# A fourth score tile moved behind the weighting: two small-head attentions of a decoder on one core

## The chip, the cores and the metric

The kernel runs on one core of one Trainium2 chip. The metric is the device time of one launch in microseconds (us); the core has five engines that run their own instruction streams: TensorE (PE, its weight loads shown apart as PEld), VectorE (DVE), ScalarE (ACT), GpSimd (POOL) and SyncE (SP). They meet only at semaphores.

## The reference

The program is a two-layer decoder over 8 sequences of 512 positions and 256 features: in layer 0 a state-space block, a cross attention over 1024 context rows and a quantised feed-forward; in layer 1 a self attention over the 512 positions, an attention of latents, and a ternary feed-forward. The change touches the two attentions with 16 heads of 16 features each. Both compute this (the second takes queries, keys and values from one projection and adds its input):

```python
qh = _split_heads(q @ wq.T + bq, b)
kh = _split_heads(k @ wk.T + bk, b)
vh = _split_heads(v @ wv.T + bv, b)
inv_sqrt_depth = 1.0 / jnp.sqrt(jnp.float32(DEPTH))
logits = jnp.einsum('bhqd,bhkd->bhqk', qh, kh) * inv_sqrt_depth
weights = jax.nn.softmax(logits, axis=-1)
out = jnp.einsum('bhqk,bhkd->bhqd', weights, vh)
out = out.transpose(0, 2, 1, 3).reshape(b, -1, D_MODEL)
return out @ wo.T + bo
```

## The kernel before

One function, `attention`, serves both: called with tag `ca` (1024 keys) and later with tag `aa` (512 keys). The 16 heads form four groups of four. A **unit** is one sequence and one group, so there are 32 units in each call; a unit has KT **steps**, one for each 128 keys: 8 steps in `ca`, 4 in `aa`. That makes 256 and 128 steps.

In one step PE issues, in an order written out by hand at the end of its block (L1822 to L1847):

- four **score tiles** (`scores`, matmul on L1776), one per head: 128 keys by 512 queries into one bank of `s_ps`. There are three banks, taken in turn, so tile n needs the exponential of tile n-3 to have been read out (`score_bank` waits on `p_done`). The first and third tile use rows 0 to 48 of the array, the second and fourth rows 64 to 112.
- some **maximum pairs** (`max_pair`, L1769): scores the other way round, queries on the partitions, for a unit that comes later. A pair is two matmuls, one on rows 0 to 47 and one on rows 64 to 111, into one of the two buffers of `m_ps`; DVE takes the row maximum (`reduce_pair`, L1909), and PE may use the buffer again after that. `pairs_of` splits a step's pairs into `early` (behind the second tile), `late` (behind the third) and `behind` (at the step's end).
- the **weighting** of the step before (`weigh`, L1785): four heads' probabilities times values into `o_ps`. It needs all four exponentials of the step before.
- in some steps one more thing from `after`, between the early pair and the third tile: in step 0 (OUT) `project` (L1809), in step 2 (TURN) `turn` (L1794), and in step 3 of every other unit `turn_back` (L1801), which takes a turn of `s_ps` itself.

ACT computes the exponentials of the four tiles in their order (`weight`, L1871), out of `s_ps` into `pr`, and in step 1 copies out the finished unit (`keep_output`, L1860). DVE, besides the maxima, negates and transposes them once per unit (L1917, L1920), normalises the turned output (L1926, L1930) and adds the projection (L1937).

How many pairs a step has, and where, is set by these lines. In `ca` every step has two: early and late, but in steps 0 and 2 early and behind. In `aa` steps 0 and 2 have one late pair, and steps 1 and 3 have early, late and behind.

```python
PAIRS = {8: (2, 2, 2, 2, 2, 2, 2, 2), 4: (1, 3, 1, 3)}[KT]
...
if PAIRS[kt] == 1:
    return [], pairs, []
if PAIRS[kt] == 2 and kt in (OUT, TURN):
    return pairs[0:1], [], pairs[1:2]
return pairs[0:1], pairs[1:2], pairs[2:]
```

Of the kernel before, what the change touches and what calls it, by code (L numbers as in the profile page):

```python
# [1615 lines left out]
def attention(nc, io, g, semctx, tag, keys, loads, bo, bv, beside=None):  # L1616
# [22 lines left out]
    def after(unit, kt):  # L1639

        if kt == TURN and unit > 0:
            yield "turn", unit - 1
        if kt == BACK and unit > 0 and unit % 2 == 0:
            yield "back", unit // 2 - 1
        if kt == OUT and unit > GROUPS:
            yield "project", unit - GROUPS - 1

    def pairs_of(unit, kt):

        if unit == 0:  # L1650
            first = MP + FIRST + sum(PAIRS[:kt]) + sum(CATCH_UP[:kt])
            pairs = list(range(first, first + PAIRS[kt] + CATCH_UP[kt]))
            return pairs[0:1], pairs[1:2], pairs[2:]
        first = MP * (unit + 1) + AHEAD + sum(PAIRS[:kt])
        pairs = [j for j in range(first, first + PAIRS[kt]) if j < MP * UNITS]
# [5 lines that stand above are left out]
# [22 lines left out]
    with ExitStack() as ctx:  # L1683
# [31 lines left out]
        with nc.Block() as block:  # L1715
# [21 lines left out]
            def _(pe):  # L1737
                def score_bank(kind, n):

                    before, i = s_turns.before(kind, n)  # L1740
                    if before == "tile":
                        pe.wait_ge(p_done, i + 1)
                    elif before == "back":
                        pe.wait_ge(on_t_done, i + 1)
                    return s_ps[:, s_turns.bank(kind, n), :]

                def max_banks(kind, n):

                    before, i = m_turns.before(kind, n)
                    if before == "max":  # L1750
                        pe.wait_ge(m_reduced, i + 1)
                    elif before == "turn":
                        pe.wait_ge(on_done, i + 1)
                    elif before == "project":
                        pe.wait_ge(x_done, i + 1)
                    elif before == "bias":
                        pe.wait_ge(bias_step, KD + 2)
                    return m_ps[:, m_turns.bank(kind, n), :, :]

                def max_pair(j):  # L1760

                    unit, y = j // MP, j % MP
                    u, r, qt, half = unit % GROUPS, y // (NT * HALVES), y // HALVES % NT, y % HALVES
                    if y == 0:
                        pe.wait_ge(keys_loaded[u], KEY_LOADS * (unit // GROUPS + 1))
                    out = max_banks("max", j)
                    for i in range(2):
                        rows = slice(64 * i, 64 * i + STACK)
                        last = pe.matmul(out[:, i, :], qs[rows, u, r, qt:T:NT], ks[rows, u, r, half * T:(half + 1) * T],  # L1769
                                         start=True, stop=True)  # L1770
                    last.then_inc(m_ready, 1)

                def scores(unit, u, kt, h):
                    rows, r = slice(64 * (h % 2), 64 * (h % 2) + STACK + 1), h // 2
                    out = score_bank("tile", GH * (unit * KT + kt) + h)
                    pe.matmul(out, ks[rows, u, r, kt * P:(kt + 1) * P], qs[rows, u, r, :], start=True, stop=True).then_inc(s_ready, 1)  # L1776

                def weigh(unit, u, kt):

                    if kt == 0:  # L1780
                        pe.wait_ge(ot_done, unit)
                        pe.wait_ge(values_loaded[u], VALUE_LOADS * (unit // GROUPS + 1))
                    pe.wait_ge(p_done, GH * (unit * KT + kt + 1))
                    for h in range(GH):
                        last = pe.matmul(o_ps[32 * h:32 * h + 32, :], vs[:, u, kt, h, :], pr[:, 2 * (kt % 2) + h // 2, h % 2, :],  # L1785
                                         start=(kt == 0), stop=(kt == KT - 1))
                    last.then_inc(pv_done, 1)

                def turn(unit):

                    pe.wait_ge(ot_done, unit + 1)
                    out = max_banks("turn", unit)
                    for qt in range(NT):
                        last = pe.transpose(out[:, 0, qt * P:(qt + 1) * P], ot[:, qt * P:(qt + 1) * P], g.ident[:, :])  # L1794
                    last.then_inc(turned, 1)

                def turn_back(pair):
                    pe.wait_ge(on_done, 2 * pair + 2)
                    out = score_bank("back", pair)
                    for qt in range(NT):  # L1800
                        last = pe.transpose(out[:, qt * P:(qt + 1) * P], on[:, qt, :], g.ident[:, :])  # L1801
                    last.then_inc(back, 1)

                def project(n):
                    b, j = n // NT, n % NT
                    pe.wait_ge(on_t_done, KD * (b + 1))
                    out = max_banks("project", n)
                    for k in range(KD):
                        last = pe.matmul(out[:, 0, 0:D], on_t[:, b % 2, k, j * P:(j + 1) * P], w_o[:, k, :],  # L1809
                                         start=(k == 0), stop=(k == KD - 1))  # L1810
                    last.then_inc(proj_ready, 1)
# [10 lines left out]
                for unit in range(UNITS):  # L1822
                    u = unit % GROUPS
                    pe.wait_ge(shift_done, 64 * (unit + 1))
                    for kt in range(KT):
                        early, late, behind = pairs_of(unit, kt)
                        scores(unit, u, kt, 0)
                        scores(unit, u, kt, 1)
                        for j in early:
                            max_pair(j)  # L1830
                        for kind, n in after(unit, kt):
                            if kind == "turn":
                                turn(n)
                            elif kind == "back":
                                turn_back(n)
                            else:
                                project(n)
                        scores(unit, u, kt, 2)
                        for j in late:
                            max_pair(j)  # L1840
                        scores(unit, u, kt, 3)
                        if kt > 0:
                            weigh(unit, u, kt - 1)
                        elif unit > 0:
                            weigh(unit - 1, (u - 1) % GROUPS, KT - 1)
                        for j in behind:
                            max_pair(j)  # L1847
                weigh(UNITS - 1, GROUPS - 1, KT - 1)
                turn(UNITS - 1)
                turn_back(UNITS // 2 - 1)  # L1850
# [1665 lines left out]
```

## Time and profile before

| what | value |
|---|---|
| three runs, median | 5193.1 us (5183.59 to 5194.74) |
| profiled execution: span from first to last instruction | 5187.8 us |
| first and last start of a score tile, `ca` | 987.5 and 1755.4 us |
| first and last start of a score tile, `aa` | 2104.4 and 2531.0 us |
| PE / DVE / ACT / POOL busy | 93% / 70% / 57% / 51% |

The profile gives the profiled execution's span and no separate time for what lies around it; the span lies 5.3 us under the median of the runs and inside their spread. Busy shares are means over stages with different limits. A matmul's duration in the trace is that of one pipelined instruction, so starts, and not durations, tell how fast PE goes through its list.

### The profile page before, as it was taken

What the parts mean: (1) busy time and instruction counts of PE and PEld (TensorE: products, weight loads), DVE (VectorE), ACT (ScalarE), POOL (GpSimd) and SP (SyncE); (2) the same over time, 40 slices, a digit from 0 to 9 for tenths busy, and PEclk for the clock granted to TensorE, in tenths of its full rate; (3) what the DMA queues carried; (4) which work ended last, traced back from release to release, by engine and by line L of the source; (5) the groups of instructions that cost most, each with busy time, mean ns of one, the idle gap of its engine ahead of it and who ended that gap; (6) DMA issues with size and microseconds to landing.
All of it is one profiled execution on the core that took longest, in us unless ns stands there. A gap on an engine that the chain in (4) does not pass through costs nothing. (4 is left out here: it accounts for less than half of the span.)

```text
span 5187.8 us, 71148 instructions
## 1 busy us (share of the span) xinstructions
PE 4826.5 (93%) x23995; PEld 2643.1 (51%) x24010; DVE 3645.6 (70%) x6559; ACT 2944.7 (57%) x6256; POOL 2639.4 (51%) x1567
## 2 busy tenths in 40 slices
PE   6899997899999898899879999999999999999976
PEld 5555555344444487344445555555555555555533
DVE  8666666788888587788656666666676666666658
ACT  5677773477777654567534444444544444454457
POOL 5555554200000251530147878777787878777740
PEclk9999998799999999799989999999999999999989
DMA  6566667432222005432454333333334333343300
GB/s 219 194 232 239 232 231 237 133 88 71 74 74 69 12 1 184 124 92 82 155 142 98 80 95 88 88 90 85 96 80 98 86 90 90 86 97 78 90 17 29
DMA packets 344186, 576.28 MB, mean 111 GB/s; under 512 B 49120, under 2 KB 142368, under 8 KB 342800
## 3 DMA queue, kind: packets, MB, share of 16 engines
q1 hardware_dynamic: 341616, 567.53, 38.1%
q8 instruction: 193, 3.16, 0.3%
q10 hardware_dynamic: 2208, 4.20, 0.2%
q14 instruction: 169, 1.38, 0.1%
HBM read 335.54 MB, written 201.85 MB: 104 GB/s over the span
## 5 line engine op out<-in xcount | busy, mean ns | idle before, releaser
L3005 POOL TENSOR_TENSOR la_acc<-la_acc,la_pr 128x1024 f32<-128x1024 f32 x704 | 1696.6, 2410 | 491.9 <-ACT la_pr L2964 456.5
L2964 ACT ACTIVATE la_pr<-la_s_ps 128x512 f32<-128x512 f32 x1536 | 794.1, 603 | 972.4 <-PE la_s_ps L2813 970.3
L2820 PE MATMUL la_o_ps<-la_pr,lw_vf 128*64 128x512 f32 x3072 | 743.9, 605 | 0.0
L2812 PE MATMUL la_s_ps<-la_q_hl,lw_k_hh 128*128 128x512 f32 x1536 | 691.8, 450 | 1.8 <-ACT la_q_hs L2940 1.4
L1909 DVE TENSOR_REDUCE ca_mx<-ca_m_ps 128x2 f32<-128x1024 f32 x512 | 600.7, 1217 | 118.5 <-PE ca_m_ps L1769 118.5
L1871 ACT ACTIVATE ca_pr<-ca_s_ps 128x512 f32<-128x512 f32 x1024 | 542.0, 600 | 205.4 <-PE ca_s_ps L1776 202.1
L3026 DVE TENSOR_REDUCE la_mx<-la_m_ps 128x2 f32<-128x1024 f32 x384 | 462.9, 1205 | 212.0 <-PE la_m_ps L2795 203.8
L2813 PE MATMUL la_s_ps<-la_q_hs,lw_k_l 65*128 65x512 f32 x1536 | 608.3, 396 | 0.0
L3026 DVE TENSOR_REDUCE la_mx<-la_misc 128x2 f32<-128x1024 f32 x384 | 465.8, 1213 | 1.3 <-PE la_misc L2795 1.3
L2812 PEld LDWEIGHTS la_s_ps<-la_q_hl,lw_k_hh 128*128 128x128 f32 x1536 | 290.0, 189 | 243.2 <-ACT la_pr L2964 103.8
L2820 PEld LDWEIGHTS la_o_ps<-la_pr,lw_vf 128*64 128x64 f32 x3072 | 186.3, 136 | 346.4 <-issue 227.8
L1909 DVE TENSOR_REDUCE aa_mx<-aa_m_ps 128x2 f32<-128x1024 f32 x256 | 306.2, 1215 | 70.5 <-PE aa_m_ps L1769 67.3
L1871 ACT ACTIVATE aa_pr<-aa_s_ps 128x512 f32<-128x512 f32 x512 | 275.3, 602 | 121.7 <-PE aa_s_ps L1776 121.7
L1776 PE MATMUL ca_s_ps<-cl_qs,cl_ks 49*128 49x512 f32 x1024 | 324.9, 465 | 9.5 <-ACT ca_pr L1871 6.3
L2813 PEld LDWEIGHTS la_s_ps<-la_q_hs,lw_k_l 65*128 65x128 f32 x1536 | 292.3, 190 | 36.6
L3038 DVE RECIPROCAL la_rden<-la_den 128x128 f32<-128x128 f32 x256 | 241.1, 944 | 88.7 <-ACT la_den L2950 88.7
L2363 POOL MEMSET ff_zeros<- 128x4 f32 x1 | 0.1, 102 | 595.8 <-POOLq L3402 595.8
L3050 DVE TENSOR_TENSOR g_x<-g_x,la_misc 128x512 f32<-128x512 f32 x128 | 88.1, 688 | 302.0 <-PE la_misc L2839 302.0
L1769 PE MATMUL ca_m_ps<-cl_ks,cl_qs 48*128 48x512 f32 x1024 | 253.9, 492 | 41.2 <-DVE ca_mx L1909 35.3
L1785 PE MATMUL ca_o_ps<-ca_pr,cl_vs 128*32 128x512 f32 x2048 | 276.2, 612 | 0.0
L3021 DVE TENSOR_TENSOR la_q_hl<-la_misc,la_q_hl 64x512 fp32r<-64x512 f32 x128 | 88.1, 689 | 242.5 <-ACT la_q_hl L2930 240.4
L1776 PEld LDWEIGHTS ca_s_ps<-cl_qs,cl_ks 49*128 49x128 f32 x1024 | 135.5, 190 | 233.5 <-ACT ca_pr L1871 190.1
(414 smaller groups left out, 8980.3 us busy)
## 6 DMA issues: line engine op xcount, KB each, us to landing
lw_k_hh<-scratch_k_high SPq DMA_DIRECT2D x128, 512.0 KB, 6.5
scratch_k_high<-sc_k_high SPq DMA_DIRECT2D x128, 256.0 KB, 2.6
scratch_k_low<-sc_k_low SPq DMA_DIRECT2D x128, 256.0 KB, 2.8
lw_w_parts<-scratch_w_parts SPq DMA_DIRECT2D x64, 512.0 KB, 6.1
lw_k_l<-scratch_k_low SPq DMA_DIRECT2D x64, 512.0 KB, 8.4
lw_vf<-scratch_xv SPq DMA_DIRECT2D x64, 512.0 KB, 4.1
cl_ks<-scratch_k_rows SPq DMA_DIRECT2D x384, 64.0 KB, 2.8
scratch_vaug<-sc_v SPq DMA_DIRECT2D x16, 1024.0 KB, 4.4
```

Of the source, the lines that this page charges most:

```text
L1769: last = pe.matmul(out[:, i, :], qs[rows, u, r, qt:T:NT], ks[rows, u, r, half * T:(half + 1) * T], start=True, stop=True)
L1776: pe.matmul(out, ks[rows, u, r, kt * P:(kt + 1) * P], qs[rows, u, r, :], start=True, stop=True).then_inc(s_ready, 1)
L1785: last = pe.matmul(o_ps[32 * h:32 * h + 32, :], vs[:, u, kt, h, :], pr[:, 2 * (kt % 2) + h // 2, h % 2, :], start=(kt == 0), stop=(kt == K ...
L1871: act.activation(pr[:, 2 * (kt % 2) + h // 2, h % 2, :], s_ps[:, s_turns.bank("tile", n), :], ACT.Exp, scale=scale).then_inc(p_done, 1)
L1909: dve.tensor_reduce(mx[:, unit % 2, qt, r:GH:2, half], m_ps[:, m_turns.bank("max", j), :, :], AX.X, ALU.max).then_inc(m_reduced, 1)
L2812: pe.matmul(s_ps[:, bank, :], k_hh[:, par, h, keys], q_hl[:, par, h, :], start=True, stop=False)
L2813: pe.matmul(s_ps[:, bank, :], k_l1[:, par, h, keys], q_hs[:, par, h, :], start=False, stop=True).then_inc(s_ready, 1)
L2820: last = pe.matmul(o_ps[XD * h:XD * h + XD, :], vf[:, par, st, XD * h:XD * h + XD], pr[:, st % LAG, h, :], start=(st == 0), stop=(st == XT ...
L2964: act.activation(pr[:, st % LAG, h, :], s_ps[:, (2 * st + h) % 3, :], ACT.Exp, scale=scale).then_inc(p_done, 1)
L3005: pool.tensor_tensor(total, total, exps, ALU.add).then_inc(acc_done, 1)
L3026: dve.tensor_reduce(mx[:, qt, :, c], pair_banks(i)[:, :, :], AX.X, ALU.max).then_inc(m_reduced, 1)
L3038: dve.reciprocal(rden[:, part], den[:, part]).then_inc(rden_done, 1)
```

## The change

In every step of both attentions the fourth score tile is issued after the weighting and after the pairs of the kind `behind`, no longer ahead of them. Nothing else moves, and no instruction is added or removed. ACT, DVE, POOL and SP keep their order; the banks are handed out in the same order too, since `s_turns` and `m_turns` count tiles and pairs apart and each kind keeps its sequence.

```diff
                         scores(unit, u, kt, 2)
                         for j in late:
                             max_pair(j)
-                        scores(unit, u, kt, 3)
                         if kt > 0:
                             weigh(unit, u, kt - 1)
                         elif unit > 0:
                             weigh(unit - 1, (u - 1) % GROUPS, KT - 1)
                         for j in behind:
                             max_pair(j)
+                        scores(unit, u, kt, 3)
```

On PE, in a `ca` step with an early and a late pair (steps 1 and 3 to 7; the cut begins at a step's first tiles), the order before was the following. `ca_s_ps` are score tiles, `ca_m_ps` maximum pairs, `ca_o_ps` the weighting (whose four matmuls the trace shows as eight, and the projection's two as four).

```order
L1776 MATMUL ca_s_ps<-cl_qs,cl_ks 128x512 x2
L1769 MATMUL ca_m_ps<-cl_ks,cl_qs 128x512 x2
L1776 MATMUL ca_s_ps<-cl_qs,cl_ks 128x512
L1769 MATMUL ca_m_ps<-cl_ks,cl_qs 128x512 x2
L1776 MATMUL ca_s_ps<-cl_qs,cl_ks 128x512
L1785 MATMUL ca_o_ps<-ca_pr,cl_vs 32x512 x4
```

And now, from the same kind of place; the first row is the fourth tile of the step before and the first two of this one.

```order
L1776 MATMUL ca_s_ps<-cl_qs,cl_ks 128x512 x3
L1769 MATMUL ca_m_ps<-cl_ks,cl_qs 128x512 x2
L1776 MATMUL ca_s_ps<-cl_qs,cl_ks 128x512
L1769 MATMUL ca_m_ps<-cl_ks,cl_qs 128x512 x2
L1785 MATMUL ca_o_ps<-ca_pr,cl_vs 32x512 x4
L1776 MATMUL ca_s_ps<-cl_qs,cl_ks 128x512 x3
```

The weighting now stands between the late pair and the fourth tile, and the fourth tile runs straight into the next step's first two.

On PE, in step 0 of a `ca` unit (with `project`, L1809) the order before was this, up to the third tile of step 1.

```order
L1776 MATMUL ca_s_ps<-cl_qs,cl_ks 128x512 x2
L1769 MATMUL ca_m_ps<-cl_ks,cl_qs 128x512 x2
L1809 MATMUL ca_m_ps<-cl_w_o,ca_on_t 128x256 x2
L1776 MATMUL ca_s_ps<-cl_qs,cl_ks 128x512 x2
L1785 MATMUL ca_o_ps<-ca_pr,cl_vs 32x512 x4
L1769 MATMUL ca_m_ps<-cl_ks,cl_qs 128x512 x2
L1776 MATMUL ca_s_ps<-cl_qs,cl_ks 128x512 x2
L1769 MATMUL ca_m_ps<-cl_ks,cl_qs 128x512 x2
L1776 MATMUL ca_s_ps<-cl_qs,cl_ks 128x512
```

And now:

```order
L1776 MATMUL ca_s_ps<-cl_qs,cl_ks 128x512 x3
L1769 MATMUL ca_m_ps<-cl_ks,cl_qs 128x512 x2
L1809 MATMUL ca_m_ps<-cl_w_o,ca_on_t 128x256 x2
L1776 MATMUL ca_s_ps<-cl_qs,cl_ks 128x512
L1785 MATMUL ca_o_ps<-ca_pr,cl_vs 32x512 x4
L1769 MATMUL ca_m_ps<-cl_ks,cl_qs 128x512 x2
L1776 MATMUL ca_s_ps<-cl_qs,cl_ks 128x512 x3
L1769 MATMUL ca_m_ps<-cl_ks,cl_qs 128x512 x2
```

The third and fourth tile stood together behind the projection; now the third stands alone there, and the fourth behind the step's second pair, next to the tiles of step 1.

## Rows read from the trace of the kernel before

**Rows 1.** The page's first line.

```profile
span 5187.8 us, 71148 instructions
```

**Rows 2.** Score tiles of each attention: count, duration in ns, first and last start.

```profile
L1776 PE MATMUL ca_s_ps<-cl_qs,cl_ks x1024: 386/497/793, 987.5 to 1755.4; 49*128 49x512 f32 x171
L1776 PE MATMUL aa_s_ps<-al_qs,al_ks x512: 386/493/793, 2104.4 to 2531.0; 49*128 49x512 f32 x171
```

**Rows 3.** Who waited for whom, 1000 to 1750 us: us, times, longest.

```profile
ACT ca_pr L1871 <- PE ca_s_ps L1776: 194.9, 322, 2.5
...
PEld ca_s_ps L1776 <- ACT ca_pr L1871: 185.5, 345, 0.9
```

**Rows 4.** Timeline of PE, one `ca` step: start, us, engine, line, operation, count.

```profile
1317.01 0.50 PE L1776 MATMUL ca_s_ps<-cl_qs,cl_ks 49*128 49x512 f32 x2
1317.35 0.76 PE L1769 MATMUL ca_m_ps<-cl_ks,cl_qs 48*128 48x512 f32 x3
1317.59 0.40 PE L1776 MATMUL ca_s_ps<-cl_qs,cl_ks 49*128 49x512 f32 x1
1317.83 0.40 PE L1769 MATMUL ca_m_ps<-cl_ks,cl_qs 48*128 48x512 f32 x1
1318.25 0.50 PE L1776 MATMUL ca_s_ps<-cl_qs,cl_ks 49*128 49x512 f32 x1
1318.68 1.07 PE L1785 MATMUL ca_o_ps<-ca_pr,cl_vs 128*32 128x512 f32 x8
1319.68 0.50 PE L1776 MATMUL ca_s_ps<-cl_qs,cl_ks 49*128 49x512 f32 x2
```

**Rows 5.** Timeline of ACT, the same step, the next, and one exponential alone.

```profile
1317.60 2.06 ACT L1871 ACTIVATE ca_pr<-ca_s_ps 128x512 f32<-128x512 f32 x4 [0.89 <-PE ca_s_ps L1776]
1320.27 2.07 ACT L1871 ACTIVATE ca_pr<-ca_s_ps 128x512 f32<-128x512 f32 x4 [0.61 <-PE ca_s_ps L1776]
...
1309.71 0.60 ACT L1871 ACTIVATE ca_pr<-ca_s_ps 128x512 f32<-128x512 f32 x1 [0.32 <-PE ca_s_ps L1776]
```

**Rows 6.** Timeline of PE, steps 0 and 1 of one `ca` unit.

```profile
1303.70 0.50 PE L1776 MATMUL ca_s_ps<-cl_qs,cl_ks 49*128 49x512 f32 x2
1304.04 0.40 PE L1769 MATMUL ca_m_ps<-cl_ks,cl_qs 48*128 48x512 f32 x2
1304.37 1.13 PE L1809 MATMUL ca_m_ps<-cl_w_o,ca_on_t 128*128 128x256 f32 x4
1305.43 0.51 PE L1776 MATMUL ca_s_ps<-cl_qs,cl_ks 49*128 49x512 f32 x2
1305.87 1.06 PE L1785 MATMUL ca_o_ps<-ca_pr,cl_vs 128*32 128x512 f32 x8
1306.86 0.62 PE L1769 MATMUL ca_m_ps<-cl_ks,cl_qs 48*128 48x512 f32 x2
1307.32 0.40 PE L1776 MATMUL ca_s_ps<-cl_qs,cl_ks 49*128 49x512 f32 x2
...
1308.81 0.63 PE L1769 MATMUL ca_m_ps<-cl_ks,cl_qs 48*128 48x512 f32 x2 [0.61 <-DVE ca_mx L1909]
1309.28 0.40 PE L1776 MATMUL ca_s_ps<-cl_qs,cl_ks 49*128 49x512 f32 x1
1309.60 1.06 PE L1785 MATMUL ca_o_ps<-ca_pr,cl_vs 128*32 128x512 f32 x8
1310.60 0.51 PE L1776 MATMUL ca_s_ps<-cl_qs,cl_ks 49*128 49x512 f32 x2
```

**Rows 7.** Timeline of DVE in the same stretch.

```profile
1307.53 3.49 DVE L1909 TENSOR_REDUCE ca_mx<-ca_m_ps 128x2 f32<-128x1024 f32 x3 [1.50 <-PE ca_m_ps L1769]
```

**Rows 8.** Timeline of PE, `aa` step 3 of a unit with `turn_back`.

```profile
2307.69 0.66 PE L1801 MATMUL aa_s_ps<-g_ident,aa_on 128*128 128x128 f32 x4
2308.28 0.50 PE L1776 MATMUL aa_s_ps<-al_qs,al_ks 49*128 49x512 f32 x1
```

**Rows 9.** Stretch by stretch: PE, PEld, DVE, ACT, POOL busy (count), granted clock, DMA.

```profile
1252.00:1372.00 120.00, 114.55 (x693) 52.66 (x694) 100.88 (x106) 88.36 (x169) 0.00 (x0) 1.00 0.27 72
```

## Prediction on record

> **What bounds the kernel now.** The span is 5187.8 us [rows 1]. I read the score tiles first, for the place of the change: they run from 987.5 to 1755.4 us in the first attention (`ca`) and from 2104.4 to 2531.0 us in the second (`aa`) [rows 2]. That is 768 us for 32 units of 8 steps, 24.0 us per unit, and 427 us for 32 units of 4 steps, 13.3 us per unit. Nothing outside these 1195 us is touched.
>
> Next the waits. In most of `ca` ACT waits 322 times for a score tile, 195 us in all, and PE's weight loads wait 345 times for an exponential, 186 us in all [rows 3]. Two engines that wait for each other once a step form a loop, so neither one's busy time is the bound; the loop's latency is. The timeline of one regular step (two early matmuls, two late ones, no projection or turn) shows the loop [rows 4, 5]. The first tile starts at 1317.01; its exponential at 1317.60, 0.59 later. The fourth tile, which needs that exponential's bank, starts at 1318.25, 0.65 after the exponential's start; the late pair has started by 1317.83, so PE stands still between. The weighting follows at 1318.68 (0.43), and the next step's first tile at 1319.68 (1.00). 0.59 + 0.65 + 0.43 + 1.00 = 2.67 us, which is the step. ACT needs 2.06 us for its four exponentials and stands idle for 0.61 [rows 5]; DVE needs 3.49 us for three maxima [rows 7], so 2.33 for a step's two. Both have slack in a regular step.
>
> **The change, part by part.** It adds and removes nothing, so each cost is a change of who waits.
>
> *Regular steps* (4 to 7 of a `ca` unit, 128 in all). The wait for the first exponential in front of the fourth tile goes: the weighting fills it. What is late next? With three banks the third tile of a step takes the bank of the fourth tile of the step before. Until now that tile's exponential had ended by the time of the third tile, since the weighting stood between. Now the fourth tile starts only behind the weighting, together with the next step's first tile, and its exponential is read out 1.24 us later (0.59 + 0.65, the latencies above). PE comes to the third tile much sooner: two slots after, 0.34 + 0.24 = 0.58 [rows 4]. So the third tile now waits 0.66, and behind it in PE's list stand the late pair, the weighting and the next fourth tile. The new loop is: fourth tile to its exponential 0.59; exponential to the next step's third tile 0.65; third tile, from a standstill, to the late pair 0.34 (as from the first tile to the early pair); pair to weighting 0.33 (as from the pair at 1304.04 to the projection, another full-height matmul [rows 6]; the tile at 1309.28 to the weighting takes 0.32 [rows 6]); weighting to fourth tile 1.00. Sum 2.91. The late pair's slot has come into the loop, from which the old order kept it out: **+0.24 a step**. The trace does not show a weighting straight behind a late pair. Lower bound: the pair costs only 0.24 behind the third tile, as it does behind the third tile at 1317.59 that runs without a standstill: +0.14. Upper bound: the weighting is reached 0.43 behind the pair, as behind the fourth tile at 1318.25: +0.34. I take 0.24, because the third tile will start from a standstill and the pair behind it will not.
>
> The Trainium skill ("Perfetto Trace Analysis", Optimization Strategy) says that the same gap repeating on the engine that should be saturated can mean too little SBUF or PSUM for the next tile. The repeated gap at 1317.83 to 1318.25 agrees; by that rule the three banks stay the limit, and an order that keeps them moves the gap and does not close it.
>
> *Steps 0 and 2 of a `ca` unit* (projection, turn). Before, four tiles and the early pair took three slots, since tiles one and two, the pair's two halves, and tiles three and four ran at the same time on different rows of the array (all three show as x2 at one start [rows 6]). Now tiles four, one and two and the two halves of the pair stand ahead of the projection: five half-height matmuls, three slots instead of two. The third tile stands alone behind the projection and costs what the two cost together. So one slot more, **+0.24**: 3.62 (1303.70 to 1307.32 [rows 6]) becomes 3.86. The fourth exponential is not late here, as the projection takes 1.06 (1304.37 to 1305.43 [rows 6]).
>
> *Steps 1 and 3 of a `ca` unit*, behind these. Here the late pair waits for DVE: PE stands still until 1308.81, because the pair at 1306.86 reached DVE only at 1307.53, after 1.50 idle [rows 6, 7]. This is unchanged, counted from that pair. Then came the fourth tile (0.47) and the weighting (0.32 more), 0.79 together; now the weighting comes straight behind the pair, 0.47 plus the 0.08 by which a weighting's spacing exceeds a tile's (0.32 against 0.24), 0.55. So **-0.24**: 3.28 (1307.32 to 1310.60 [rows 6]) becomes 3.04. This is the change's one gain. In step 3 of every second unit the transposes of `turn_back` take the bank of the step before's fourth tile and must wait for its exponential: from the tiles, about 0.49 to the exponential's start when the tile ran without a standstill, 0.65 to its end, 0.59 for the transposes (2307.69 to 2308.28 [rows 8]), 0.34, 0.33, 1.00: 3.40, against 3.28 before if that step was as long as step 1: +0.12 instead of -0.24.
>
> Per `ca` unit: 4 x 0.24 + 2 x 0.24 - 2 x 0.24 = +0.96, and 0.36 more in every second: 1.14 on average, times 32 = **+36 us**.
>
> *`aa`*. Step 0 has the projection and a late pair: the fourth tile's slot leaves the end and one comes in front of the projection, about 0. Step 1 is the loop above with a third pair behind the weighting, as before: +0.24, less some 0.03 because the copy of the finished unit held the loop up already. Step 2's end is set by DVE, whose first maximum comes 0.24 later in step 1 while step 2 itself begins 0.21 later, and the fourth tile's 0.24 leaves the end: -0.21. Step 3: +0.24, with `turn_back` some 0.1 more. Sum +0.24 to +0.34 a unit, times 32 = **+9 us**.
>
> The last unit of each call ends with an extra exponential ahead of the last weighting, about 1 us each; left in the rounding. Sum: 36 + 9 = +45. On the profiled execution's span 5187.8 + 45 = 5233; the median of the runs lies 5.3 above the span, so 5238.
>
> Cover: PE's granted clock was 1.00, the upper of its two levels (2.4 GHz), in a stretch of `ca` in which PE stood still in every step [rows 9], and PE will stand still as briefly (0.66 us), so I count nothing for the clock.
>
> **The rivals.** About 0.2%, 10 us, can be told from no change here.
>
> 1. *The wait is filled and nothing takes its place* (faster). If the third tile did not wait, a regular step would be PE's own list: 0.34 + 0.24 + 0.24 + 0.33 + 1.00 = 2.15, and DVE's 2.33 would bound it: -0.34 x 128 = -44, about 5149. It holds if the fourth exponential ends within 0.58 of its tile's start; it starts at 0.59, so only a bank I have counted wrongly would save it. A lesser form: the late pair lies wholly beside the third tile, the third tile reaches the weighting in 0.43, a regular step stays 2.67, and steps 0 and 2 don't pay the slot: -0.48 a unit, +0.36 in half of them, -10 us in `ca` and about -5 in `aa`: 5178. Against it: the late pair has a half on the third tile's own rows, and in [rows 4] that half starts 0.24 behind it. The skill ("TensorE: Matmul & The Clock Gate", Why this matters for your kernels) has small-K matmuls in different row groups run at the same time, starts at most 4 ns apart, and the trace agrees (x2 in 0.50 us at 1317.01). By that rule alone the eight half-height matmuls of a regular step would fill four slots instead of five, 2.67 - 0.24 = 2.43 a step, -31 us, 5162. Chance 0.07 for all of it.
> 2. *The losses and the gain cancel* (no change): the regular step at its lower bound or under it and steps 0 and 2 without the extra slot: 4 x 0.10 - 0.48 + 0.18 = +0.1 a unit, 5196. Chance 0.08.
> 3. *Slower than forecast*: the weighting behind a pair at the upper bound, 0.43, in most of the 384 steps: 0.10 x 384 = +38 more, 5276. A pair's weights load longer than a tile's, which speaks for it; the projection behind a pair at 0.33 speaks against. Chance 0.05.
>
> **How the numbers follow.** Forecast 0.80, rivals 0.07, 0.08, 0.05. Forecast: 5238; its own range, with 0.14 to 0.34 a regular step (the upper end only in part of them), the runs' spread of some 5 us either way and the estimates in `aa`, 5212 to 5258. I widen it down to 5208 and up to 5260 for the cases beside it. Faster 0.07, same 0.08, slower 0.85.
>
> **What would show it.** In the profile after: in regular steps the first two tiles start with the fourth of the step before, the third tile's weight load waits about 0.6 for an exponential, and steps are 2.91 apart; the waits of a fourth tile for the first exponential are gone; steps 1 and 3 are about 0.24 shorter; ACT waits for PE longer in all than before; DVE's busy time is unchanged. It would be wrong if the third tile started without that wait, or if a late pair took no time of its own between third tile and weighting.

## The result, and the profile after

The changed kernel takes 5243.1 us (median of 4 runs, 5228.0 to 5269.7) against 5188.4 us for the kernel before (4 runs): ratio 1.0109, 95% interval 1.0091 to 1.0127. It is slower, as forecast, and inside the range. A second set of six runs gave 5238.6 us, 1.010 (1.0078 to 1.0121).

The page's first line of the profile after, against [rows 1]:

```profile
span 5226.2 us, 71148 instructions
```

The score tiles of the two attentions (count, duration in ns, first and last start), against [rows 2]:

```profile
L1776 PE MATMUL ca_s_ps<-cl_qs,cl_ks x1024: 385/493/793, 987.0 to 1778.6; 49*128 49x512 f32 x171
...
L1776 PE MATMUL aa_s_ps<-al_qs,al_ks x512: 385/492/794, 2129.8 to 2571.2; 49*128 49x512 f32 x171
```

The span is 38.4 us longer. From first to last tile `ca` went from 767.9 to 791.6 us and `aa` from 426.6 to 441.4: 23.7 + 14.8 = 38.5, all of it. The median of the runs moved by 55 us, 16 more than the profiled pair; where those come from is told with the last two experiments.

The waits from 1000 to 1750 us (us in total, times, longest), against [rows 3]: the wait of ACT for PE grew from 195 to 227 us, that of PE's weight loads for ACT from 186 to 254.

```profile
PEld ca_s_ps L1776 <- ACT ca_pr L1871: 254.1, 393, 0.8
ACT ca_pr L1871 <- PE ca_s_ps L1776: 226.7, 269, 2.9
```

A regular step on PE (start, us, engine, line, operation, count), against [rows 4]:

```profile
1323.97 0.73 PE L1776 MATMUL ca_s_ps<-cl_qs,cl_ks 49*128 49x512 f32 x3
1324.32 0.62 PE L1769 MATMUL ca_m_ps<-cl_ks,cl_qs 48*128 48x512 f32 x2
1325.15 0.50 PE L1776 MATMUL ca_s_ps<-cl_qs,cl_ks 49*128 49x512 f32 x1 [0.22 <-ACT ca_pr L1871]
1325.16 0.73 PE L1769 MATMUL ca_m_ps<-cl_ks,cl_qs 48*128 48x512 f32 x2
1325.82 1.07 PE L1785 MATMUL ca_o_ps<-ca_pr,cl_vs 128*32 128x512 f32 x8
1326.81 0.50 PE L1776 MATMUL ca_s_ps<-cl_qs,cl_ks 49*128 49x512 f32 x2
```

And on ACT, against [rows 5]:

```profile
1324.50 2.06 ACT L1871 ACTIVATE ca_pr<-ca_s_ps 128x512 f32<-128x512 f32 x4 [1.06 <-PE ca_s_ps L1776]
1327.34 2.06 ACT L1871 ACTIVATE ca_pr<-ca_s_ps 128x512 f32<-128x512 f32 x4 [0.78 <-PE ca_s_ps L1776]
```

The reader sees the loop closed where the forecast put it. The fourth tile of the step before starts at 1323.97 with the first two of this one; its exponential, the first of the four in ACT's row, at 1324.50 (0.53); the third tile, released by that exponential, at 1325.15 (0.65); the weighting at 1325.82 (0.67, the late pair in between); the next fourth tile at 1326.81 (0.99). Sum 2.84. The idle row at the third tile shows only 0.22, since the early pair's duration reaches into the wait: it started at 1324.32 and its second half 0.22 later.

Steps 0 and 1 of a unit on PE, against [rows 6]:

```profile
1310.71 0.73 PE L1776 MATMUL ca_s_ps<-cl_qs,cl_ks 49*128 49x512 f32 x3
1311.06 0.62 PE L1769 MATMUL ca_m_ps<-cl_ks,cl_qs 48*128 48x512 f32 x2
1311.61 1.13 PE L1809 MATMUL ca_m_ps<-cl_w_o,ca_on_t 128*128 128x256 f32 x4
1312.67 0.50 PE L1776 MATMUL ca_s_ps<-cl_qs,cl_ks 49*128 49x512 f32 x1
1313.10 1.06 PE L1785 MATMUL ca_o_ps<-ca_pr,cl_vs 128*32 128x512 f32 x8
1314.09 0.62 PE L1769 MATMUL ca_m_ps<-cl_ks,cl_qs 48*128 48x512 f32 x2
1314.55 0.62 PE L1776 MATMUL ca_s_ps<-cl_qs,cl_ks 49*128 49x512 f32 x3
...
1316.04 0.62 PE L1769 MATMUL ca_m_ps<-cl_ks,cl_qs 48*128 48x512 f32 x2
1316.59 1.06 PE L1785 MATMUL ca_o_ps<-ca_pr,cl_vs 128*32 128x512 f32 x8
1317.58 0.50 PE L1776 MATMUL ca_s_ps<-cl_qs,cl_ks 49*128 49x512 f32 x2
```

The projection comes 0.90 behind the first tiles instead of 0.67: that is the third slot. In step 1 the weighting stands 0.55 behind the late pair, and no fourth tile between.

Step lengths in `ca`, as medians of the distances between starts over the units from the sixth on (before: first tile to first tile; after: fourth tile of the step before to fourth tile):

| step | before | after | forecast |
|---|---|---|---|
| 0 (projection) | 3.62 | 3.84 | 3.86 |
| 1 | 3.27 | 3.03 | 3.04 |
| 2 (turn) | 3.14 | 3.37 | 3.38 |
| 3, without / with `turn_back` | 3.27 / 3.27 | 3.03 / 3.39 | 3.04 / 3.40 |
| 4 to 7, each | 2.67 | 2.84 | 2.91 |
| unit, without / with `turn_back` | 23.98 / 23.96 | 24.63 / 25.01 | +0.96 / +1.32 |

### The profile page after: what moved, and what is told of

It is laid out like the page before. It is cut to its first block and busy times, and to the rows that moved or that the text cites. A ratio compares the mean times of both kernels' runs of the same rounds, so it can differ in the third digit from the quotient of the medians.

```text
span 5226.2 us, 71148 instructions
## 1 busy us (share of the span) xinstructions
PE 4849.5 (93%) x23995; PEld 2674.9 (51%) x24010; DVE 3648.2 (70%) x6559; ACT 2928.9 (56%) x6256; POOL 2637.4 (50%) x1567
## 3 DMA queue, kind: packets, MB, share of 16 engines
q8 instruction: 193, 3.16, 0.3%
## 5 line engine op out<-in xcount | busy, mean ns | idle before, releaser
L1769 PE MATMUL ca_m_ps<-cl_ks,cl_qs 48*128 48x512 f32 x1024 | 339.4, 493 | 12.9 <-DVE ca_mx L1909 7.1
L1776 PE MATMUL ca_s_ps<-cl_qs,cl_ks 49*128 49x512 f32 x1024 | 311.3, 463 | 40.9 <-ACT ca_pr L1871 40.8
L1769 PEld LDWEIGHTS ca_m_ps<-cl_ks,cl_qs 48*128 48x128 f32 x1024 | 228.1, 307 | 89.0 <-DVE ca_mx L1909 57.8
```

## Experiments

The theory: the step is a loop of latencies through one score bank, and whatever PE issues between a tile that waits for that bank and the weighting is paid in every step. Rival A: there is no loop, PE's list just got longer, because tiles and pairs now share the array's rows differently. Rival B: the loss is the granted clock.

**The late pair taken out of the loop**, in the changed kernel:

```diff
-                        scores(unit, u, kt, 2)
                         for j in late:
                             max_pair(j)
+                        scores(unit, u, kt, 2)
```

> The changed kernel with the late pair moved ahead of the third tile, in both attentions. Theory (the loop runs from the fourth tile through its exponential to the third tile of the next step, which takes the same bank, and on to the weighting and the next fourth tile): whatever stands between third and fourth tile is in the loop, so taking the late pair out of there shortens a regular step of ca from 2.84 by 0.23 to 2.61, while steps 0 and 2 (no late pair) stay at 3.84 and 3.37 and steps 1 and 3 get longer (3.26 against 3.03), since there the pair waits for VectorE and the third tile now waits behind it. ca as a whole then about 791 - 29 + 7 = 769 us, the launch some 20 us under the changed kernel. Rival A (no bank: the step is PE's own list, which became longer because tiles and pairs share the rows differently): the list has the same instructions, regular steps stay within 0.05 of 2.84. Rival B (the whole loss is the TensorE clock): regular steps stay at 2.84 too, as they were read at the upper clock.

Measured: 5226.1 us (6 runs, 5222.8 to 5237.8), ratio to the kernel before 1.007 (1.0056 to 1.0083), so under the changed kernel. Steps 4, 5 and 7 took 2.61, step 6 2.80; step 0 3.84, step 1 3.26, step 2 3.37, step 3 3.27 or 3.52 with the transposes. A regular step on PE:

```profile
1295.19 0.74 PE L1776 MATMUL ca_s_ps<-cl_qs,cl_ks 49*128 49x512 f32 x3
1295.54 1.08 PE L1769 MATMUL ca_m_ps<-cl_ks,cl_qs 48*128 48x512 f32 x4
1296.47 0.41 PE L1776 MATMUL ca_s_ps<-cl_qs,cl_ks 49*128 49x512 f32 x1
1296.81 1.06 PE L1785 MATMUL ca_o_ps<-ca_pr,cl_vs 128*32 128x512 f32 x8
1297.80 0.50 PE L1776 MATMUL ca_s_ps<-cl_qs,cl_ks 49*128 49x512 f32 x2
```

The same instructions in another order give 2.61 instead of 2.84, at the same clock: rival B falls for the regular step, and rival A as far as it takes the list to be as long in any order. A list whose length depends on the order is left to the next two runs, for the row says more. It shows step 5: there the third tile comes 1.28 behind the fourth, not the 1.18 that the bank needs, and without a wait, and the weighting 0.34 behind that tile. One step earlier, in step 4, the third tile (1293.77) comes 1.18 behind the fourth (1292.59) and the weighting 0.43 behind it. So PE's list and the loop are equally long here, and either gives the 2.61. In step 6 the late pair waits for DVE, whose maximum ends at 1274.14 in one unit; the pair starts at 1274.19. `ca` as a whole took 781.4 us where 769 was expected, as step 6 gained almost nothing and steps 1 and 3 both got longer; `aa` took 446.6, 5 us more than with the change.

**A fourth bank.** The kernel uses eight banks of PSUM (four for the pairs, three for tiles, one for the output). To give the tiles a fourth without using more, the pairs were cut to one matmul and one bank each; the row maxima of the second head of a pair are left out, and DVE reads the first head's twice.

```diff
-    S_BANKS = 3
+    S_BANKS = 4
...
-        m_ps = pool_.ps("m_ps", [P, 2, 2, T])
+        m_ps = pool_.ps("m_ps", [P, 2, 1, T])
...
-                    for i in range(2):
+                    for i in range(1):
...
```

> The changed kernel with four banks for score tiles. To free the bank the maximum pairs are cut to their first matmul, so the row maxima of the second head of a pair are not computed (VectorE reads the first head's twice, over as many elements). Theory (bank loop): the third tile no longer needs the bank of the fourth tile of the step before; that loop is gone and regular steps of ca fall from 2.84 to what VectorE allows, 2.3 to 2.4. Rival A (PE's own list) and rival B (clock): 2.8 to 2.85 as before. A third possibility, that the weighting's own wait for the fourth exponential binds as much as the bank: the loop fourth tile, exponential, weighting, fourth tile is 0.53 + 0.65 + 1.0 = 2.2 and would not show.

**Its control**, the same with `S_BANKS = 3`:

> The control of the run with four banks: maximum pairs cut to their first matmul in the same way (the second head's row maxima are not computed), but three banks. Theory: the late pair's one matmul still takes a slot behind the third tile on the same rows, the loop is whole, regular steps of ca stay at 2.75 to 2.85. Rival A (PE's own list): 128 row slots fewer, so a shorter step with three banks as with four.

Measured, one run each: regular steps of 2.26, 2.50, 2.81 and 2.26 (2.46 on average) with four banks, and 2.84 to 2.85, all four, with three. First four banks, then three:

```profile
1290.37 0.73 PE L1776 MATMUL ca_s_ps<-cl_qs,cl_ks 49*128 49x512 f32 x3
1290.71 0.39 PE L1769 MATMUL ca_m_ps<-cl_ks,cl_qs 48*128 48x512 f32 x1
1290.95 0.40 PE L1776 MATMUL ca_s_ps<-cl_qs,cl_ks 49*128 49x512 f32 x1
1291.18 0.52 PE L1769 MATMUL ca_m_ps<-cl_ks,cl_qs 48*128 48x512 f32 x1
1291.63 1.06 PE L1785 MATMUL ca_o_ps<-ca_pr,cl_vs 128*32 128x512 f32 x8
1292.63 0.50 PE L1776 MATMUL ca_s_ps<-cl_qs,cl_ks 49*128 49x512 f32 x2
```

```profile
1343.97 0.73 PE L1776 MATMUL ca_s_ps<-cl_qs,cl_ks 49*128 49x512 f32 x3
1344.31 0.40 PE L1769 MATMUL ca_m_ps<-cl_ks,cl_qs 48*128 48x512 f32 x1
1345.15 0.50 PE L1776 MATMUL ca_s_ps<-cl_qs,cl_ks 49*128 49x512 f32 x1 [0.45 <-ACT ca_pr L1871]
1345.49 0.40 PE L1769 MATMUL ca_m_ps<-cl_ks,cl_qs 48*128 48x512 f32 x1
1345.82 1.06 PE L1785 MATMUL ca_o_ps<-ca_pr,cl_vs 128*32 128x512 f32 x8
1346.82 0.50 PE L1776 MATMUL ca_s_ps<-cl_qs,cl_ks 49*128 49x512 f32 x2
```

This settles it. With three banks the third tile waits 1.18 behind the fourth, half the pairs or all of them; with four it comes 0.58 behind, and the wait is gone. What is left is PE's list (2.26) in two steps and DVE in the two others: there its row shows six maxima without a pause, behind the negation of the unit. The weighting's own wait for the fourth exponential, the third possibility of the expectation, gives 0.53 + 0.65 + 1.00 = 2.18 and lies just under that.

```profile
1286.47 7.05 DVE L1909 TENSOR_REDUCE ca_mx<-ca_m_ps 128x2 f32<-128x1024 f32 x6
```

The launch with four banks took 5146.9 us, some 45 under the kernel before, but it leaves out half the pairs' matmuls; it is a measure, not a version. The Trainium skill's line on consistent bubbles and PSUM ("Perfetto Trace Analysis", Optimization Strategy) agrees: the repeated gap ahead of the third tile went with the fourth bank, and the step fell from 2.84 to 2.46 in the same order. The control's launch took 5252.0 us, mostly because the clock stood at its lower level (granted 0.50) from 990 to 1140 us, at the beginning of `ca`; its first five units took 172 us, against 125 in the changed kernel. Step lengths are read behind that.

**The pair's place alone.** The change also moves the second pair of steps 0 and 2. In the kernel before, that pair ahead of the weighting, in `ca`, with the fourth tile left ahead of both:

```diff
                         scores(unit, u, kt, 3)
+                        if KT == 8:
+                            for j in behind:
+                                max_pair(j)
                         if kt > 0:
                             weigh(unit, u, kt - 1)
...
-                        for j in behind:
-                            max_pair(j)
+                        if KT != 8:
+                            for j in behind:
+                                max_pair(j)
```

> The kernel before, with the second maximum pair of a turn or projection step of ca moved ahead of the weighting and the fourth tile left where it was, ahead of both: the change's second half alone. Theory: the fourth tile's place is what cost time; the pair's place only feeds VectorE earlier. Step 0 falls from 3.62 to about 3.4, step 1 from 3.27 to 2.7 (its late pair finds VectorE done), step 2 rises from 3.14 to 3.6 (the pair waits for VectorE ahead of the weighting), step 3 falls from 3.27 to 2.7; a unit of ca 23.96 to about 23.05, the launch some 25 us under the kernel before. Rival: weighting first matters more than VectorE's early pair, steps 0 and 2 lose what steps 1 and 3 gain, no change within 0.2%.

Measured: 5169.4 us (5 runs, 5168.7 to 5175.9), ratio 0.9959 (0.9947 to 0.9971). Steps: 0 3.61, 1 2.70, 2 3.61, 3 2.66 without and 3.16 with the transposes. Step 0 was expected at 3.4 and stayed: PE has no idle time in it in either order, so its list has the same length. DVE's rows for steps 0 and 1, against [rows 7]:

```profile
1268.78 1.23 DVE L1913 TENSOR_REDUCE ca_mx<-ca_m_ps 128x2 f32<-128x1024 f32 x1 [0.31 <-PE ca_m_ps L1769]
1269.93 0.41 DVE L1941 TENSOR_TENSOR g_x<-g_x,ca_m_ps 128x256 f32<-128x256 f32 x1
1270.73 1.23 DVE L1913 TENSOR_REDUCE ca_mx<-ca_m_ps 128x2 f32<-128x1024 f32 x1 [0.40 <-PE ca_m_ps L1769]
1272.40 2.36 DVE L1913 TENSOR_REDUCE ca_mx<-ca_m_ps 128x2 f32<-128x1024 f32 x2 [0.44 <-PE ca_m_ps L1769]
```

DVE gets the pair 0.40 after its last work instead of 1.50, and step 1's late pair no longer finds it busy. In the changed kernel the pair also moved ahead of the fourth tile but still stood behind the weighting, so DVE got it no sooner.

**One wait instead of two.** Why 0.53 and not 0.59 from tile to exponential? The first exponential of a step waits for its tile and for an old weighting (`pv_done`), the others for their tile alone. The kernel before with probabilities of three steps kept, and the second wait moved to the fourth exponential:

```diff
-        pr = pool_.sb("pr", [P, 4, 2, T])
+        pr = pool_.sb("pr", [P, 6, 2, T])
...
-                        if unit * KT + kt > 1:
-                            act.wait_ge(pv_done, unit * KT + kt - 1)
                         weight(unit, kt, 0)
                         weight(unit, kt, 1)
...
                         weight(unit, kt, 2)
+                        if unit * KT + kt > 1:
+                            act.wait_ge(pv_done, unit * KT + kt - 1)
                         weight(unit, kt, 3)
```

> The kernel before, in its own order, with probabilities of three steps kept instead of two, so that ScalarE's wait for a weighting moves from the first exponential of a step to the fourth. Theory: the first exponential's start 0.59 behind its tile, against 0.53 for the others, is the price of its second wait, and it stands in the loop of the order before (first tile, exponential, fourth tile, weighting); the fourth exponential stands in none. Regular steps of ca fall from 2.67 to 2.61, and the launch by some 8 to 14 us. Rival: the first tile of two that start together simply takes longer to be ready; then nothing changes (2.67).

Measured: 5181.6 us (11 runs, 5168.3 to 5188.5), ratio 0.9983 (0.9972 to 0.9993), 6 us less where 8 to 14 were expected; regular steps 2.60 to 2.61, as expected. The first tile and its exponential, of PE and of ACT:

```profile
1300.68 0.50 PE L1776 MATMUL ca_s_ps<-cl_qs,cl_ks 49*128 49x512 f32 x2
...
1303.29 0.51 PE L1776 MATMUL ca_s_ps<-cl_qs,cl_ks 49*128 49x512 f32 x2
```

```profile
1301.22 2.07 ACT L1871 ACTIVATE ca_pr<-ca_s_ps 128x512 f32<-128x512 f32 x4 [0.54 <-PE ca_s_ps L1776]
```

0.54 instead of 0.59: the second wait costs 0.06 of latency, although the weighting that it waits for ends 0.43 us before the tile does. The trace of the kernel before shows how: ACT has a semaphore instruction of its own (L1870, 17 ns) for the tile, and the exponential carries the wait for the weighting. In 108 regular steps that instruction starts 0.53 behind the tile, where an exponential with one wait would start, and the exponential 0.06 behind it (medians).

**What came out best.** The pair ahead of the weighting where that pays (step 0, and step 2 of units without the transposes), and the single wait, both in the kernel before. The single wait is the last edit unaltered; the condition on the pair is shown against the run before that one:

```diff
-                        if KT == 8:
+                        if KT == 8 and (kt == OUT or unit % 2):
                             for j in behind:
                                 max_pair(j)
```

> The second maximum pair ahead of the weighting in step 0 of every ca unit and in step 2 of the units without the transposes of step 3, the fourth tile where it stood before, and the three-step probabilities with ScalarE's wait on the fourth exponential. Theory: a ca unit of 23.25 (without the transposes) and 23.4 (with them), less 0.06 in each of five to seven steps: about 22.9 to 23.1, and the launch at 5150 to 5160. Rival (the wait costs nothing): 5164, a little under the run with the pair ahead alone.

Measured: 5156.5 us (6 runs, 5151.0 to 5167.7), ratio 0.9942 (0.9925 to 0.9958); units of 22.96 and 23.18. This version beats both kernels.

**The changed kernel again, and its halves,** for the 16 us that the steps don't show:

> The changed kernel once more, unaltered, to see how its time goes with the granted clock. Theory: the order costs what the steps show at the upper clock, some 35 us, and what its runs differ by among themselves goes with the mean granted clock; runs with the clock of the kernel before (0.968 to 0.970) come to 5222 to 5232, others are longer. Rival: the order itself keeps the clock lower, all runs lie at or under 0.966 and at 5236 or more.

> The changed order in the first attention (ca, 1024 keys) alone; the second keeps the order before. Theory: ca is longer by what its steps show, 24 us (23.97 to 24.82 a unit), aa stays at 13.3 a unit, the launch is some 24 us over the kernel before and its runs spread no more than that kernel's. Rival (the change keeps the clock lower in general): over 24 us, with mean clocks under 0.966 among the runs.

> The changed order in the second attention (aa, 512 keys) alone; the first keeps the order before. Theory: in aa 0.27 us a unit at the upper clock, 8 us, and on top the longer stretch at the lower clock at its start that both profiles of the changed kernel show: 8 to 45 us over the kernel before, with the spread of runs and the mean clocks down to 0.960 that the changed kernel shows. Rival (the long stretch at the lower clock comes from ca's order, or from nothing in the order): 8 us over the kernel before, clocks of 0.967 to 0.971.

The halves differ from the kernel before only in where one call of `scores` stands (shown against the changed kernel):

```diff
+                        if KT != 8:
+                            scores(unit, u, kt, 3)
                         if kt > 0:
...
+                        if KT == 8:
+                            scores(unit, u, kt, 3)
```

(for `ca` alone; with 4 in place of 8 for `aa` alone). Measured: `ca` alone 5212.4 us (5 runs), 1.0041 (1.0028 to 1.0054); `aa` alone 5200.6 us (12 runs), 1.0024 (1.0008 to 1.0041). Times go with the mean granted clock of the run:

| kernel | runs | mean clock | us |
|---|---|---|---|
| before, beside these two | 17 | 0.967 to 0.971 | 5184 to 5198 |
| changed, both sets | 5 of 10 | 0.966 to 0.968 | 5228 to 5236 |
| changed, both sets | 5 of 10 | 0.959 to 0.964 | 5242 to 5270 |
| `ca` alone | 3 of 5 | 0.971 to 0.972 | 5208 to 5212 |
| `ca` alone | 2 of 5 | 0.966 to 0.967 | 5220 to 5229 |
| `aa` alone | 9 of 12 | 0.968 to 0.973 | 5184 to 5203 |
| `aa` alone | 3 of 12 | 0.961 to 0.963 | 5221 to 5230 |

The changed kernel's two runs at 0.968 took 5228 and 5229 us, inside the 5222 to 5232 that were expected, so the rival by which all its runs lie at or under 0.966 falls. `ca` alone spreads more than was expected, 21 us where the kernel before has 14. At nearly equal clock `ca` alone costs some 22 us (5208 to 5212 at 0.971 to 0.972, against 5184 to 5191 at 0.970 to 0.971) and `aa` alone some 8 (5198 to 5203 against 5184 to 5198, both at 0.967 to 0.970). A mean clock of 0.964 or less was in none of the 45 runs of the kernel before that stood beside the experiments, in none of 5 runs of `ca` alone, in 3 of 12 of `aa` alone and in 5 of 10 of the changed kernel. The profile of `aa` alone fell on one of those. Its stretch from 2131 to 2213 us, and two of the changed kernel's, at the beginning of `aa` and behind it (PE, PEld, DVE, ACT, POOL busy with counts, granted clock, DMA):

```profile
2131.00:2213.00 82.00, 80.76 (x289) 29.93 (x289) 44.42 (x50) 38.45 (x73) 59.89 (x49) 0.52 0.34 91
```

```profile
2143.00:2182.00 39.00, 38.71 (x136) 14.29 (x140) 21.04 (x25) 18.55 (x35) 37.55 (x24) 0.50 0.49 135
2200.00:2239.00 39.00, 37.24 (x215) 18.10 (x219) 31.91 (x39) 26.67 (x53) 6.48 (x12) 1.00 0.29 82
```

At 0.50, the lower level (1.2 GHz), PE does 136 matmuls in 39 us instead of 215, and units take 19 to 21 us instead of 13 to 14. So 10 us there do what 13.5 / 19.6 x 10 = 7 us do at the upper level, and cost some 3. The theory that ties the low clocks to the order of `aa` is favoured by the counts; with 3 runs in 12 it is not settled. Nor are such stretches bound to `aa` or to the new order: in the profile of `ca` alone the granted clock was 0.50 from 1755 to 1789 us, mostly in the last unit of `ca`, and in the profile of `aa` alone, where `ca` keeps the order before, 0.61 from 1735 to 1765 us. The profiles of the kernel before and of the changed kernel had 1.00 in the last unit.

## Why the prediction was right, and where it was off

**The loop.** Right, as to place and order: fourth tile, exponential, third tile, late pair, weighting, fourth tile. The fourth bank with its control shows that the bank closes it. Of its five terms four came within 0.01 (0.65; 0.34 and 0.33, together 0.67; 1.00 against 0.99). The mis-sized term is "fourth tile to its exponential 0.59": it measured 0.53. The 0.59 was taken from a first tile, whose exponential has a second wait, and the run with one wait shows that this is the difference. So a regular step rose by 0.17, not 0.24; over 128 steps that is 9 us of the 45.

**Steps 0 to 3.** Right within 0.02 each: the extra slot ahead of projection and turn (+0.22 and +0.23 against +0.24), the gain behind them (-0.24 against -0.24), and the transposes' wait for the fourth exponential (3.39 against 3.40; fourth tile to transposes 1.18 against 1.14, and 0.56 against 0.59 on to the third tile).

**The sum over `ca`.** +24 against +36. Nine of the twelve are the regular step. The rest is the first five units, which have no projection: together they rose by 1.0 us. The first of them ran in part at the lower clock in both kernels (granted 0.69 before and 0.70 after in its first 30 us) and took 30.2 us before, 29.0 after.

**`aa`.** From the sixth unit on a unit rose from 13.28 to 13.53, +0.25 (the forecast said +0.24 to +0.34), 8 us over 32 units. The parts are less close: steps 0 to 3 were forecast at 0, +0.21, -0.21 and +0.24 (+0.34 with the transposes) and measured +0.01, +0.14, -0.16 and +0.18 (+0.33), so the errors cancel in part. But `aa` is 14.8 longer in the profiled pair. The other 7 are in its first five units, which run in part at the lower clock. Here the step "I count nothing for the clock" failed: it had been read from the middle of `ca`, and the beginning of `aa` stood at the lower clock in the profile before too.

**The total.** 5238 against 5243 is closer than its parts, and that is luck. The forecast set its 45 us on a median of 5193; the four runs of the kernel before that stand beside the changed one have a median of 5188. Of the 55 us between the medians the steps made 24 + 8 = 32, where the forecast had 45; 7 came from the first units of `aa` in the profiled run, and 16 from runs with a lower mean clock than that one. What lowers it is open.

**The rivals.** The faster one, a third tile that finds its bank free, needs the fourth bank: then it comes true, 2.46 (with half the pairs' matmuls; the list alone was 2.26 there, not the rival's 2.15). Its packing of half-height matmuls is real, as the Trainium skill says ("TensorE: Matmul & The Clock Gate", Why this matters for your kernels): of the three tiles in one row after the change (x3, 0.73 us) the first two, on different rows of the array, start 3 ns apart. The third starts 0.33 later, beside a half of the early pair. So the fourth tile takes no slot of its own in a regular step, but the list was not the bound. The slower rival, 0.43 from pair to weighting, did not come: third tile to weighting took 0.67 in all, as with 0.33.

## What to carry to other kernels

Where tiles go round a few banks, trace one bank: tile, reader, next tile in that bank, and on along the issuing engine's list back to where the chain began. Here the weighting was in that loop in both orders, so filling one wait with it opened another; what helped was to have nothing else beside it (2.84 to 2.61), fewer waits on the reader (0.06), or one more bank (2.84 to 2.46, with half the pairs). And look for the engine that gets its next work late: giving DVE the pair it had waited 1.50 for ahead of the weighting, together with its like in step 2, was worth 23 us (5192.4 to 5169.4), at no other change.

## What the runs showed of the hardware

An exponential with two semaphores to wait for starts 0.59 us behind its tile's start, with one 0.53 to 0.54, though what the second one stands for had ended 0.43 us before the tile; one of the two waits is a semaphore instruction of its own in the trace, 0.06 ahead of the exponential.

A matmul on rows of the array that were free started ahead of one that PE was given before it: in [rows 4] the second half of the late pair starts beside the third tile (both at 1317.59), and its first half, on that tile's rows, at 1317.83.

And PE stayed at the lower of its two clocks for 41 us in one profile of the changed kernel (some 80 in another, and in that of `aa` alone; 150 at the beginning of `ca` in the run with three banks) while it was busy for 38.71 of 39.00 us (144.82 of 150.00); what ends such a stretch these runs don't tell.
